# Two selective-scan layers with experts: the step size by one Softplus activation in place of Exp, Ln and corrections

**Profiler page.** The page is one execution under the profiler, slowest core; times in us unless marked ns, Lnnn a source line. Parts: engine busy times, 40 slices in busy tenths (PEclk is TensorE's granted clock), DMA queues, the critical chain, the costliest instruction groups (busy, mean ns, idle before and its releaser), DMA issues. The chain is left out here.

```text
span 3378.1 us, 39566 instructions
## 1 busy us (share of the span) xinstructions
PE 3018.5 (89%) x11504; PEld 1715.4 (51%) x11504; DVE 2659.2 (79%) x3528; ACT 2297.3 (68%) x3491; POOL 2346.7 (69%) x1680
## 2 busy tenths in 40 slices
PE   3589999999999999998789998999977799999997
PEld 1157676767676667776334433443432344444443
DVE  5989999999999997554799999999997445555543
ACT  2467676767767766664676677667653688888887
POOL 3579888888888887774587888887784244444443
PEclk7689999999999999999899999999999899999999
DMA  3034444444444444553222222222222122222222
GB/s 97 13 89 134 126 132 128 122 134 125 125 131 124 132 120 131 145 147 107 60 69 69 72 72 67 75 69 69 73 72 66 64 99 99 105 105 104 105 105 90
DMA packets 199619, 335.40 MB, mean 99 GB/s; under 512 B 21379, under 2 KB 57380, under 8 KB 199020
## 3 DMA queue, kind: packets, MB, share of 16 engines
q1 hardware_dynamic: 199404, 332.86, 33.1%
HBM read 325.69 MB, written 7.09 MB: 99 GB/s over the span
## 5 line engine op out<-in xcount | busy, mean ns | idle before, releaser
L1452 POOL TENSOR_TENSOR c_hc<-c_h,c_c_rep 128x1024 f32<-128x1024 f32 x256 | 603.2, 2361 | 196.7 <-DVE c_h L1503 139.7
L1503 DVE TENSOR_TENSOR_SCAN c_h<-c_decay,c_carry,c_v_ps 128x512 f32<-128x512 f32 x512 | 632.7, 1276 | 0.0
L1987 POOL TENSOR_TENSOR d_acc<-d_acc,d_prod 128x512 f32<-128x512 f32 x240 | 310.6, 1308 | 449.1 <-DVE d_prod L2055 449.0
L1945 ACT ACTIVATE d_hmid<-d_up,d_b 128x1024 f32<-128x1024 f32 x512 | 531.6, 1117 | 76.6 <-PE d_up L1840 76.4
L1351 ACT ACTIVATE c_decay<-c_dt,c_a_cols 128x512 f32<-128x512 f32 x512 | 359.5, 719 | 299.5 <-DVE c_h L1503 286.8
L1197 PE MATMUL c_y_ps<-c_hc,ident 128*128 128x512 f32 x1024 | 501.5, 613 | 64.5 <-POOL c_hc L1452 55.9
L716 POOL TENSOR_TENSOR ab_inner_low<-ab_inner,ab_inner_high 128x512 fp32r<-128x512 f32 x264 | 341.3, 1293 | 212.2 <-ACT ab_inner_high L583 210.3
L572 ACT ACTIVATE ab_gate_ps<-ab_gate_ps,ab_raw_d 128x512 f32<-128x512 f32 x264 | 174.5, 661 | 416.4 <-PE ab_gate_ps L417 416.4
L698 POOL TENSOR_TENSOR ab_hc<-ab_h,ab_c_rep 128x512 f32<-128x512 f32 x256 | 331.2, 1294 | 72.5 <-DVE ab_h L779 67.2
L2055 DVE SCALAR_TENSOR_TENSOR d_prod<-d_ring,d_b,d_w_rep 128x512 f32<-128x512 f32 x240 | 180.1, 751 | 245.7 <-PE d_ring L1850 190.9
L1840 PE MATMUL d_up<-d_heads,d_w 128*128 128x512 f32 x1024 | 327.6, 437 | 19.7 <-ACT d_hmid L1945 19.7
(11 more groups left out here) (252 smaller groups left out, 6540.5 us busy)
## 6 DMA issues: line engine op xcount, KB each, us to landing
ab_raw_gu<-in_b_experts SPq DMA_DIRECT2D x264, 256.0 KB, 3.5
ab_w_rep<-ab_w_scratch SPq DMA_DIRECT2D x264, 256.0 KB, 3.7
c_c_rep<-c_c_scratch SPq DMA_DIRECT2D x256, 256.0 KB, 3.2
d_w_rep<-d_w_scratch SPq DMA_DIRECT2D x256, 256.0 KB
ab_raw_d<-in_b_experts SPq DMA_DIRECT2D x264, 129.0 KB, 2.1
ab_raw_x<-in_xT SPq DMA_DIRECT2D x32, 256.0 KB, 4.7
out<-xT SPq DMA_DIRECT2D x8, 512.0 KB, 6.1
xT<-in_xT SPq DMA_DIRECT2D x1, 3072.0 KB, 12.2
```

What stands on the lines that cost most here:

```text
L1452: nc.gpsimd.tensor_tensor(hc[:, q % HC], h[:, q % HR], c_rep[:, q % BC].unsqueeze(1).broadcast_to([P, PAIR, CH]), ALU.mult).then_inc(hc_re ...
L1503: nc.vector.tensor_tensor_scan(out=h[:, q % HR, m, :], data0=decay[:, i % DEC, :], data1=v_ps[m][:], initial=carry[:, i:i + 1], op0=ALU.mu ...
L1945: nc.scalar.activation(hmid[:, (2 * q + r) % HM], up_ps[(2 * q + r + c * 2 * NU) % UP][:], ACT.Gelu, bias=b1[:, e:e + 1]).then_inc(gelu_re ...
L1987: nc.gpsimd.tensor_tensor(acc[:, s, g, :], acc[:, s, g, :], prod[:, q % PR, :], ALU.add).then_inc(add_ready, 1)
```

**Old kernel.**

| | us |
|---|---|
| median of 3 runs | 3382.64 |
| lowest and highest | 3379.58, 3383.53 |
| span of the profiled execution | 3378.1 |
| PE (TensorE) busy | 3018.5 (89%) |
| DVE (VectorE) busy | 2659.2 (79%) |
| POOL (GpSimd) busy | 2346.7 (69%) |
| ACT (ScalarE) busy | 2297.3 (68%) |

**Reference program.**

```python
# layer 0: one step size per position
Delta = softplus(sequence @ W_Delta.T + b_Delta + bias_Delta)
A_bar = exp(A[None, None] * Delta[..., None])
B_bar = 1.0 / A * (A_bar - 1.0) * Bm[..., None, :]
state = state * Ab + x[..., None] * Bb          # scan, 256 features x 16 states
x = layernorm(x + y);  x = layernorm(x + experts_of_layer_0(x))

# layer 1: one step size per position and each of 512 inner features
dt = softplus(dt_in @ dt_proj_w.T + dt_proj_b)
dA = exp(dt_t[:, :, None] * A)
h = dA * h + (dt_t * u_t)[:, :, None] * B_t[:, None, :]
x = layernorm(x + y @ out_proj_w.T);  x = layernorm(x + experts_of_layer_1(x))
```

**Change tried.** In layer 0 the projection with its bias is copied to the step tile (Identity), and one Softplus activation works on that tile in place at step 30, where Ln stood. In layer 1 each of the four tiles is copied with its bias, and one Softplus over all four (128 x 2048) stands at step 26; before the first chunk there are two, one for each pair of tiles (128 x 1024). The Exp, the two Identity activations that find the rounding of 1 + w, the Ln, and the three sums on GpSimd (on VectorE for the first pair of tiles of layer 1) go, with their tiles and semaphores. The product of the step size with the input for the second pair of tiles moves from step 11 to step 9.

```diff
-                    nc.scalar.activation(step[:, s, :], work_ps[:], ACT.Relu, bias=step_bias[:]).then_inc(soft, 1)
-                    if positive(c):
-                        act.wait_ge(step_part, c * 3)
-                    nc.scalar.activation(e_abs[:], work_ps[:], ACT.Abs, bias=step_bias[:]).then_inc(work_left, 1)
-
-            def exp_abs(c, use):
+                    nc.scalar.activation(step[:, s, :], work_ps[:], ACT.Identity, bias=step_bias[:]
+                                         ).then_inc(work_left, 1)
+
+            def softplus(c, s, use):
                 act.wait_ge(work_left, use + 1)
-                nc.scalar.activation(e_abs[:], e_abs[:], ACT.Exp, scale=-1.0).then_inc(soft, 1)
-                act.wait_ge(soft, c * 5 + 2)
-                nc.scalar.activation(err[:], e_abs[:], ACT.Identity, bias=1.0).then_inc(soft, 1)
-                act.wait_ge(soft, c * 5 + 3)
-                nc.scalar.activation(err[:], err[:], ACT.Identity, bias=-1.0).then_inc(soft, 1)
-
-            def log_step(c):
-                act.wait_ge(step_part, c * 3 + 1)
-                nc.scalar.activation(e_abs[:], e_abs[:], ACT.Ln, bias=1.0).then_inc(soft, 1)
+                nc.scalar.activation(step[:, s, :], step[:, s, :], ACT.Softplus).then_inc(step_ready, 1)
...
             def decay_of(c, s, n):
                 if n == 0:
-                    act.wait_ge(step_part, c * 3 + 3)
+                    act.wait_ge(step_ready, c + 1)
...
-                        if n == Q_SPREAD[2] + 1:
-                            exp_abs(i + 1, item(i, "proj2"))
...
-                            log_step(i + 1)
+                            softplus(i + 1, 1 - s, item(i, "proj2"))
...
-            exp_abs(0, 2)
-            log_step(0)
+            softplus(0, 0, 2)
...
-            def find_error(c):
-                pool.wait_ge(soft, c * 5 + 4)
-                nc.gpsimd.tensor_tensor(err[:], e_abs[:], err[:], ALU.subtract).then_inc(step_part, 1)
-
-            def add_error(c, s):
-                pool.wait_ge(step_part, c * 3 + 1)
-                nc.gpsimd.tensor_tensor(step[:, s, :], step[:, s, :], err[:], ALU.add).then_inc(step_part, 1)
-
-            def add_log(c, s):
-                pool.wait_ge(step_part, c * 3 + 2)
-                pool.wait_ge(soft, c * 5 + 5)
-                nc.gpsimd.tensor_tensor(step[:, s, :], step[:, s, :], e_abs[:], ALU.add).then_inc(step_part, 1)
...
             def leave_dt(r, s, m):
                 act.wait_ge(dtp_ready, r * NM + m + 1)
-                if m == 0 and not is_int(r, 0):
-                    act.wait_ge(dt_ready, r * PAIRS)
-                src = (bank_b, bank_a)[m % 2]
-                nc.scalar.activation(dt[:, s, m, :], src[:], ACT.Relu, bias=dt_b[:, m:m + 1])
-                nc.scalar.activation(e[:, m, :], src[:], ACT.Abs, bias=dt_b[:, m:m + 1]).then_inc(dtp_left, 1)
-
-            def exp_abs(r, s):
-                act.wait_ge(dtp_left, (r + 1) * NM)
-                nc.scalar.activation(e[:], e[:], ACT.Exp, scale=-1.0).then_inc(w_ready, PAIRS)
-                act.wait_ge(w_ready, r * 8 + 2)
-                nc.scalar.activation(dtu[:, s], e[:], ACT.Identity, bias=1.0).then_inc(w_ready, PAIRS)
-                act.wait_ge(w_ready, r * 8 + 4)
-                nc.scalar.activation(dtu[:, s], dtu[:, s], ACT.Identity, bias=-1.0).then_inc(w_ready, PAIRS)
-
-            def log(r):
-                act.wait_ge(err_ready, (r + 1) * PAIRS)
-                nc.scalar.activation(e[:], e[:], ACT.Ln, bias=1.0).then_inc(w_ready, PAIRS)
-
-            def first_exp_abs(pair):
-                ms = slice(pair * PAIR, (pair + 1) * PAIR)
-                act.wait_ge(dtp_left, (pair + 1) * PAIR)
-                nc.scalar.activation(e[:, ms], e[:, ms], ACT.Exp, scale=-1.0).then_inc(w_ready, 1)
-                act.wait_ge(w_ready, pair * 4 + 1)
-                nc.scalar.activation(dtu[:, 0, ms], e[:, ms], ACT.Identity, bias=1.0).then_inc(w_ready, 1)
-                act.wait_ge(w_ready, pair * 4 + 2)
-                nc.scalar.activation(dtu[:, 0, ms], dtu[:, 0, ms], ACT.Identity, bias=-1.0).then_inc(w_ready, 1)
-
-            def first_log(pair):
-                ms = slice(pair * PAIR, (pair + 1) * PAIR)
-                act.wait_ge(err_ready, pair + 1)
-                nc.scalar.activation(e[:, ms], e[:, ms], ACT.Ln, bias=1.0).then_inc(w_ready, 1)
+                if m == 0 and not is_int(r, 0, 1):
+                    act.wait_ge(dtu_ready, (r - 1) * PAIRS)
+                nc.scalar.activation(dt[:, s, m, :], (bank_b, bank_a)[m % 2][:], ACT.Identity,
+                                     bias=dt_b[:, m:m + 1]).then_inc(dtp_left, 1)
+
+            def softplus(r, s, pair, pairs):
+
+                ms = slice(pair * PAIR, (pair + pairs) * PAIR)
+                act.wait_ge(dtp_left, r * NM + (pair + pairs) * PAIR)
+                nc.scalar.activation(dt[:, s, ms], dt[:, s, ms], ACT.Softplus).then_inc(dt_ready, pairs)
...
-                        exp_abs(r, t)
+                        softplus(r, t, 0, PAIRS)
...
-                        log(r)
...
             leave_dt(0, 0, 1)
-            first_exp_abs(0)
             leave_dt(0, 0, 2)
             leave_dt(0, 0, 3)
-            first_log(0)
+            softplus(0, 0, 0, 1)
+            softplus(0, 0, 1, 1)
...
-            def log_error(r, s, pair):
-                ms = pair_of(pair)
-                pool.wait_ge(w_ready, 7 if is_int(r, 0) else r * 8 + 6)
-                nc.gpsimd.tensor_tensor(dtu[:, s, ms], e[:, ms], dtu[:, s, ms], ALU.subtract).then_inc(err_ready, 1)
-
-            def add_error(r, s, pair):
-                ms = pair_of(pair)
-                pool.wait_ge(err_ready, r * PAIRS + pair + 1)
-                nc.gpsimd.tensor_tensor(dt[:, s, ms], dt[:, s, ms], dtu[:, s, ms], ALU.add).then_inc(relu_ready, 1)
-
-            def add_log(r, s, pair):
-                ms = pair_of(pair)
-                pool.wait_ge(w_ready, r * 8 + 8)
-                pool.wait_ge(relu_ready, r * PAIRS + pair + 1)
-                nc.gpsimd.tensor_tensor(dt[:, s, ms], dt[:, s, ms], e[:, ms], ALU.add).then_inc(dt_ready, 1)
...
-                        add_log(c, s, 1)
-                    if q == 11:
                         weigh_input(c, s, 1)
...
-                        if q in (24, 25):
-                            log_error(r, t, q - 24)
-                        if q in (26, 30):
-                            add_error(r, t, (q - 26) // 4)
-                        if q == 28:
-                            add_log(r, t, 0)
...
-                dve.wait_ge(w_ready, 3)
-                nc.vector.tensor_tensor(dtu[:, 0, ms], e[:, ms], dtu[:, 0, ms], ALU.subtract).then_inc(err_ready, 1)
-                dve.wait_ge(err_ready, 1)
-                nc.vector.tensor_tensor(dt[:, 0, ms], dt[:, 0, ms], dtu[:, 0, ms], ALU.add).then_inc(relu_ready, 1)
-                dve.wait_ge(relu_ready, 1)
-                dve.wait_ge(w_ready, 4)
-                nc.vector.tensor_tensor(dt[:, 0, ms], dt[:, 0, ms], e[:, ms], ALU.add).then_inc(dt_ready, 1)
```

More of the change, by code:

```diff
@@ L158, in layer0 @@
         step = sb("step", [P, 2, CH])
-        e_abs = sb("e_abs", [P, CH])
-        err = sb("err", [P, CH])
         decay = sb("decay", [P, AB, CH])
@@ L195, in layer0 @@
         work_left = sem("work_left")
-        soft = sem("soft")
-        step_part = sem("step_part")
+        step_ready = sem("step_ready")
         rep_ready = sem("rep_ready")
@@ L739, in iteration @@
                                                 xb[0][:, 1 - s].bitcast(F32), ALU.subtract).then_inc(xb_low, 1)
[L740 to L746, removed]
             pool.sem_inc(hc_ready, HR)
             low_a(0, 0)
-            find_error(0)
-            add_error(0, 0)
-            add_log(0, 0)
             over_chunks(pool, NCH, lambda c, s, first, last: iteration(c, s))
@@ L994, in layer1_scan @@
         dtu = sb("dtu", [P, 2, NM, CH])
-        e = sb("e", [P, NM, CH])
         x_dbl = sb("x_dbl", [P, CH])
@@ L1020, in layer1_scan @@
         dtp_left = sem("dtp_left")
-        w_ready = sem("w_ready")
-        err_ready = sem("err_ready")
-        relu_ready = sem("relu_ready")
         dt_ready = sem("dt_ready")
@@ L1359, in chunk @@
                         activate_gate(c - 1)
[L1360 to L1363, removed]
                     if not last:
@@ L1381, in chunk @@
                         leave_gate(c, q - 28)
-                    if q == 30 and not last:
-                        log(r)
                     if q == 31:
```

**Estimate beforehand.** It took TensorE to bound layer 0's expert stage and VectorE layer 1's scan. Terms -3.4 - 6.9 - 2 = -12.3 us (shared table) or -5.8 (own table), weighted -8, took 3382.64 to about 3375 us, range 3366 to 3383.

**Outcome.** New time over old: 0.9977, so close to no change.

The changed kernel takes 3374.9 us (median of 14 runs, 3369.13 to 3380.66) where the kernel before took 3382.15 us (14 runs): ratio 0.9977, 95% interval 0.9969 to 0.9984, some 7 to 8 us less.

The account below looks back on a forecast made before the run.

Parts of the forecast that it names:

- two cases: Softplus at step 30 of layer 0 shares a table: -12.3 us; has its own (chance 0.6): -5.8 us.
- The start of layer 0: Chain from first activation to first decay in layer 0 shrinks from 7.37 to about 3.9 us: gain 3.4.
- The start of layer 1: Product with the input at layer 1's start comes near 1619.1 instead of 1626.59, first scan held 0.6: gain 6.9 us.
- The third table load in layer 0: Softplus between the norm's Ln and Exp at step 30 adds a 1.28 us load, five iterations: +6.5 us, chance 0.6.
- Two microseconds back from GpSimd in layer 0: GpSimd sums removed from a stage where it is nearly full may return about 2 us in all.
- is worth nothing, VectorE has no idle time to give back: In layer 1's scan, work removed from each chunk gains nothing, as VectorE is busy 119.96 of 120.00 us.

Follow-up runs that it names:

- the passes put back: The changed kernel with three ScalarE passes of 128 x 2048 over a spare tile put back at step 26 of each layer 1 chunk: 3409.6 us, ratio 1.0091.

**Why the prediction was right, and which of its terms were wrong.**

I had forecast 3375 us; the kernel takes 3374.9 us. That the total fits so closely is partly luck. 3375 was the mean over two cases, -12.3 us if Softplus shared a table with Ln or Exp and -5.8 if not. It does not, so the sum to compare is -5.8 us, against -7.2 measured. In it two terms are wrong: 2 us were to come from GpSimd in layer 0 and came to nothing, and nothing was to come from the scan of layer 1, which gave 5.5 us. Smaller misses ate up part of the difference: the table loads cost 7.3 us instead of 6.5, the two starts gave 9.5 instead of 10.3, and the last steps of the scan took 1.8 us longer, of which I had not thought.

**The main cause.** The kernel is faster because layer 1's scan starts 6.6 us earlier and its chunks, no longer held up by GpSimd's extra sums, win at least another 2.7 us; it is not faster still because Softplus costs a table load on TensorE's path in each of five iterations of layer 0, 7.3 us in all. So the change is worth two things of opposite sign. In layer 1 it gains: with layer 1's part alone the kernel took 3369.54 us, 11.5 us less than before (ratio 0.9967). In layer 0 it loses: with layer 0's part alone the kernel took 3387.67 us, 6.7 us more (ratio 1.0020), although its start is shorter. The sum of both medians' differences is -4.8 us, the whole change measured -7.2 us; the intervals of the halves are 6 and 8 us wide, so the difference is within them. The traces, one execution each, do not split the time as the medians do: with layer 0's part alone the end of the five iterations stands 4.1 us late and not 6.7, and with layer 1's part alone the stretch from there to the end of the scan is 6.7 us shorter than before, with the whole change 11.3.

**The start of layer 0: right.** I had put the gain at 3.4 us, from a chain of 7.37 us that would become 3.9. The chain is now 3.94 us (copy 0.69, load 1.28, Softplus 0.63, load 1.28), and the marks in the next iterations stand 2.95 to 3.05 us earlier.

**The start of layer 1: right, where TensorE has its full clock.** I had put it at 6.9 us. From the copy that feeds the projection of the step size (1611.79 before, 1615.70 after) to the first scan it was 17.26 us and is 10.69 us: 6.57 us less. To the first product with a row of B it is 7.15 us less; the scan behind that product now waits 0.5 us for its decay, which stands behind the second Softplus and the load back (0.6 forecast). With layer 1's part alone the same stretch was 12.70 us and the gain 4.6: the last three of TensorE's four projections of the step size took 1.5 to 1.9 us there and 1.0 to 1.1 in the changed kernel. The granted clock from 1615 to 1620 us was 0.54 and 1.00.

**The third table load in layer 0: right in mechanism, 0.8 us short in size, left open as to which case holds.** I had given 0.6 to Softplus having a table that neither Ln nor Exp shares, for 5 x 1.3 = 6.5 us. So it is: the trace shows Ln, load, Softplus, load, Exp, where Ln and the removed Ln had shared one load. ScalarE is not the limit of layer 0 (104.53 us busy of 153), yet the load costs its full length, since at this step TensorE already waited for the activation of the expert (0.86 us before, 2.27 after). The five iterations lost 7.30 us, 1.46 each. That it is the load and not the Softplus was shown by an Ln of the same length in its place: 0.86 us of wait again, iterations within 0.2 us each of before, and 3364.43 us for the whole. The Trainium skill, on its page "ScalarE: Activation LUTs", section "What ACT_TABLE_LOAD costs", gives 1283 ns for the load and some 1380 ns for a drain, 2.66 us for a switch. This trace agrees on the first figure and not on the sum: from the end of the Ln (1140.96) to the start of Softplus (1142.28) it is 1.32 us, and the iteration grew by 1.46. The measurement decides. The Trainium skill, on its page "ScalarE activation tables: per-element evaluation and per-set limits", section "What a function is on this engine", has two functions in different sets one load apart and two in one set none; by that, the order Ln, Softplus, Exp had to add a load as soon as Softplus is in neither set, and the two traces show just that.

**Two microseconds back from GpSimd in layer 0: wrong.** I had argued that its sums go from a stage where it is nearly full. With the third load removed, by an Ln in the place of Softplus, and GpSimd's sums still gone, the iterations of layer 0 are 179.1, 179.5, 179.1, 179.3 and 178.3 us, before 179.1, 179.4, 179.1, 179.2 and 178.1. The sums of layer 0 were worth nothing. A busy share of 135 of 153 us says that an engine is full, not that anyone waits for it: in the 1000 us from 150 us on, the wait of TensorE for GpSimd's weight halves was 1.6 us in all.

**The scan of layer 1 "is worth nothing, VectorE has no idle time to give back": wrong by 5.5 us.** This is the step that failed. (The 5.5 us are counted from the first product with a row of B; from the first scan they are 6.1.) I read VectorE's 119.96 us of 120.00 as proof that nothing else could hold it. But the records of its instructions overlap: the products and the scans of a step last 1.29 and 2.46 us in the profile, 3.75 together, in a step of 3.54. A step can grow by 0.1 us and the profile still shows no idle time. At steps 12 to 14 of the second to the sixth chunk VectorE's steps were 3.60 to 3.67 us long. Timeline of the kernel before, starts of VectorE's products at these steps:

```profile
2032.09 1.29 DVE L1493 TENSOR_TENSOR c_v_ps<-c_dtu,c_b_ps 128x512 f32<-128x512 f32 x2
...
2035.73 1.29 DVE L1493 TENSOR_TENSOR c_v_ps<-c_dtu,c_b_ps 128x512 f32<-128x512 f32 x2
...
2039.40 1.29 DVE L1493 TENSOR_TENSOR c_v_ps<-c_dtu,c_b_ps 128x512 f32<-128x512 f32 x2
...
2043.07 1.29 DVE L1493 TENSOR_TENSOR c_v_ps<-c_dtu,c_b_ps 128x512 f32<-128x512 f32 x2
```

The changed kernel at the same steps:

```profile
2026.30 1.28 DVE L1395 TENSOR_TENSOR c_v_ps<-c_dtu,c_b_ps 128x512 f32<-128x512 f32 x2
...
2029.84 1.28 DVE L1395 TENSOR_TENSOR c_v_ps<-c_dtu,c_b_ps 128x512 f32<-128x512 f32 x2
...
2033.38 1.28 DVE L1395 TENSOR_TENSOR c_v_ps<-c_dtu,c_b_ps 128x512 f32<-128x512 f32 x2
```

3.67 us is TensorE's step. Its starts of rows of B for two of these products in the kernel before:

```profile
2031.24 0.79 PE L1188 MATMUL c_b_ps<-c_b_parts,c_sel_b 128*128 128x512 f32 x1
...
2034.90 0.80 PE L1188 MATMUL c_b_ps<-c_b_parts,c_sel_b 128*128 128x512 f32 x1
```

From step 4 on it spreads a row of B, sums two tiles and works on a convolution or a projection, without a gap, and needs 3.67 us for it, more than VectorE's 3.54. At 2035.73 the row was started only 0.83 us ahead of its product and lasts 0.80, so VectorE waits for it. TensorE lives on the lead with which it enters this stretch, and GpSimd took part of that lead away. Behind the sums GpSimd's products with C were late, and TensorE's sums waited for them. TensorE and VectorE of the kernel before at the end of a chunk and the start of the next:

```profile
1985.83 3.58 PE L1197 MATMUL c_y_ps<-c_hc,ident 128*128 128x512 f32 x4 [2.41 <-POOL c_hc L1452]
...
1995.11 1.98 PE L1197 MATMUL c_y_ps<-c_hc,ident 128*128 128x512 f32 x4 [0.72 <-POOL c_hc L1452]
...
2001.91 0.79 PE L1188 MATMUL c_b_ps<-c_b_parts,c_sel_b 128*128 128x512 f32 x1
...
2003.79 1.28 DVE L1493 TENSOR_TENSOR c_v_ps<-c_dtu,c_b_ps 128x512 f32<-128x512 f32 x2
```

The changed kernel at the same step of that chunk:

```profile
1994.83 0.79 PE L1145 MATMUL c_b_ps<-c_b_parts,c_sel_b 128*128 128x512 f32 x1
...
1998.00 1.27 DVE L1395 TENSOR_TENSOR c_v_ps<-c_dtu,c_b_ps 128x512 f32<-128x512 f32 x2
```

The row of B was started 1.88 us ahead of its product before and is started 3.17 us ahead now. TensorE loses 0.13 us of that a step: before, the lead was down to 0.83 us at step 13, and now it is still 1.76 at the row of step 15. The kernel before has a test of this in itself: its seventh chunk entered the stretch with 2.23 us, had none of these steps over 3.56 us, and took 119.4 us.

That GpSimd's sums took the lead was shown by putting them back alone, at 2.37 us each on a tile that nobody reads: the lead at step 4 is 1.88 to 1.93 us in all six chunks, the same steps are long again, six chunks take 720.45 us (720.38 before, 716.66 in the changed kernel), and the whole took 3379.22 us, 4.3 more than the changed kernel. The same six sums at 1.89 us each left the lead at 3.1 to 3.2 us and cost nothing (716.63 us for six chunks, 3372.31 us in all): below a limit GpSimd's lateness is free. The granted clock is not the difference: from 1770 to 2470 us it was 0.99 in the kernel before and in the changed one, with a short dip where one chunk passes into the next in both (0.66 from 1985 to 1990 us before, 0.75 from 1980 to 1985 in the changed kernel), and with the sums of 1.89 us it was 1.00 throughout, for the same chunks of 119.44 us.

Of the 5.5 us won in the scan 3.7 lie in those six chunks, and not all of them are GpSimd's. 1.9 lie in the long steps 12 to 15, 0.8 in a wait at step 1 of the sixth chunk (granted clock 0.83 from 2230 to 2240 us), and both kinds came back with the sums. 1.0 lie at steps 26 to 29 of the sixth chunk, where TensorE had waited 2.26 us for ScalarE's copy of the gate's tile and then worked at a granted clock of 0.70; the sums did not bring that back.

The remaining 1.8 us lie in the first chunk and are not secured. VectorE waited there for rows of B, 1.23, 0.52 and 0.64 us before and 0.23 in the changed kernel; but with layer 1's part alone, where the instructions of the scan are those of the changed kernel, it waited 1.14 us at the same row and the first chunk won only 0.3 us. First the kernel before, then that run:

```profile
1643.35 1.29 DVE L1493 TENSOR_TENSOR c_v_ps<-c_dtu,c_b_ps 128x512 f32<-128x512 f32 x2 [1.23 <-PE c_b_ps L1188]
```
```profile
1637.64 1.29 DVE L1434 TENSOR_TENSOR c_v_ps<-c_dtu,c_b_ps 128x512 f32<-128x512 f32 x2 [1.14 <-PE c_b_ps L1184]
```

With the sums of 2.37 us put back the first chunk won 1.0 us, with those of 1.89 us 0.5. How much of the 1.8 us is the removed work and how much is one execution's clock was not tried.

**What to carry to other kernels.**

An activation function that comes alone between others costs its table load, not its length (1.46 us a time here, at a step where TensorE waited for ScalarE; an Ln of the same length in its place cost nothing). Where the engine of the load is on someone's path, put the function beside a function of its own set or at a step where nobody waits. A total that comes out right does not show that its terms are. A stage in which one engine is busy at 100% can still be held by another that is 4% slower for a few steps and lives on a lead: compare the lengths of the steps of the cycle, not the idle time, and look for who takes the lead away. Here the removed work on a third engine was worth something only where it had eaten into such a lead, and a copy of that work in an experiment must have its length, not only its place.

**What the runs showed of the hardware that I had not expected.**

- Softplus stands in another table than the Ln and the Exp beside it: 16 loads for 17 Softplus activations. It runs as fast as Exp of the same shape (0.63 us for 128 x 512, 1.91 for 128 x 2048).
- A GpSimd sum of 128 x 1024 float32 lasts 2.37 us with two different inputs and 1.89 us with one tile as both.
- At the end of layer 1's scan, in the last 17 us, TensorE's granted clock was 1.00 in the kernel before and 0.80 in the changed one. The last sums, four matmuls each time, took 3.78 us instead of 1.98, and the last skip product came 57.9 us behind the one before it instead of 56.1. The three traces with layer 1 changed and nothing put back show this (0.80 or 0.81), the two with layer 1 as before do not (1.00). With the sums or the passes put back the last skip product came 56.1 to 56.2 us behind the one before it, too. So the change costs 1.8 us here, where part of the last steps runs at the lower of the clock's two levels (1.2 and 2.4 GHz): four matmuls in 3.78 us. Why the clock falls was not tried.
- The records of one engine can overlap in the profile (VectorE: 3.75 us of records in a step of 3.54), so 100% busy does not mean that nothing holds the engine.
